# A gather kernel whose GpSimd queue swaps its waits on TensorE for a fill of an unused buffer

## The chip, the cores and the metric

The kernel runs on one core of one Trainium2 chip. The metric is device time in microseconds (us) of one launch; lower is better. Engines are named as in the profile: PE is TensorE (matmul), PEld its weight loads, DVE is VectorE, ACT is ScalarE, POOL is GpSimd, SP is SyncE. L490 is line 490 of the kernel.

## What is computed

A graph with 3125 nodes of 128 features and 103125 edges, sorted by destination, goes through two passes over the edges with a dense stage between them. Cut to what matters:

```python
# pass 1: attention over edges, 4 heads of 32
q, k, v = x @ Wq.T + bq, x @ Wk.T + bk, x @ Wv.T + bv
alpha = sum(q[dst] * k[src], -1) / sqrt(32)
a = segment_softmax(alpha, dst)
conv = segment_sum(a[:, :, None] * v[src], dst) + x @ Wskip.T + bskip
# dense stage: output projection, layer norms, MLP 128 -> 512 -> 128
x = layernorm(x + block(conv))
# pass 2: messages weighted by an MLP of the edge length
w = mlp(radial(edge_weight))                  # (edges, 4, 32)
ss, vv = (s @ W_up0)[src], (v @ W_up1)[src]   # from the new x
messages = products of w, ss, vv and the unit edge vector
x = layernorm(x + segment_sum(messages, dst) @ W_out / 16)
```

## The kernel before

The edges are cut into tiles of 128 and the tiles into 202 groups of four (the last group has two). Both passes loop over the groups `q = 0..201`. Each engine has its own instruction queue, written out by hand, and the queues meet only at semaphores.

Node rows come from tables in DRAM: `kv_tab` (keys and values, 256 floats a row) in pass 1, `up_tab` (128 floats a row) in pass 2. The rows that the 128 edges of a tile need are fetched by one indirect DMA, whose descriptors GpSimd generates from a column of `src_col`. So POOL issues four indirect DMAs a group, L490 in pass 1 and L508 in pass 2, into a ring of 16 groups (`kvr`, `upr`, `RING = 16`). In pass 1 the first four groups (`XQ = 4`) take another route: L473 gathers rows of `x` itself, and TensorE multiplies them.

In pass 1 TensorE picks the queries of a group with one-hot matmuls (`queries`, L559, semaphore `qe_ready`), VectorE multiplies them with the keys (L1106) and reduces to scores; every batch of up to 8 groups then goes through a softmax chain, and some 12 groups later the values are weighted (`weigh`, L1125, `msg_ready`) and summed per destination by one-hot matmuls (`sums`, L570, `sum_ready`).

In pass 2 TensorE runs the edge MLP for two groups at a time (L723, L729), the weights of a group (`edge_weights`, L737 and L740, `w_mm`); VectorE forms the messages from the gathered rows (L1427 to L1443, the first of which waits for the rows; `g_used` marks the rows as used); TensorE sums them per destination (`sum_quad`, L751, `sum2_ready`) and VectorE adds the sums to `acc` (L1412).

POOL waits for the other engines at several places. For room in the ring it waits, from group 16, on `msg_ready` or `g_used` of the group 16 back. Beside that it waits at the border of each group from `q = 6` for TensorE's work on a group shortly before (`qe_ready`, `w_mm`), and ahead of the third tile of a group for TensorE's sums (`sum_ready`, `sum2_ready`). Between the passes it fills `acc` with zeros (L496, 128 x 6656 float32).

SP's queue loads the windows of the query table, and for every batch the rows `dst_lanes` and `ends`, each with a semaphore of its own, on which VectorE waits in `chain`, step 0.

Of the kernel before, what the change touches and what calls it, by code (L numbers as in the profile page):

```python
# [14 lines left out]
P = 128  # L15
F32 = mybir.dt.float32
BF16 = mybir.dt.bfloat16
# [10 lines left out]
QT = 4  # L28
QC = QT * P
NQ = -(-E // (P * QT))  # L30
# [11 lines left out]
XQ = 4  # L42
# [32 lines left out]
def steps_at(q):  # L75

    for b in range(BATCHES):
        if 0 <= q - STOPS[b] < CHAIN:
            return b, [n for n in (2 * (q - STOPS[b]), 2 * (q - STOPS[b]) + 1) if n < 7]
    return None, []  # L80
# [21 lines left out]
def real_tiles(q):  # L102
    return range(min(QT, REAL - QT * q))
# [20 lines left out]
def weigh_slot(j):  # L124
    return WEIGH_SLOTS[j]
# [17 lines left out]
def build(nc, a, out):  # L143
    with ExitStack() as ctx:
        def sb(name, shape, dt=F32):
            return ctx.enter_context(nc.sbuf_tensor(name, shape, dt))

        def sem(name):
            return ctx.enter_context(nc.semaphore(name))
# [16 lines left out]
        weights = sb("weights", [P, W_N])  # L166
# [8 lines left out]
        rows = sb("rows", [P, RING * QT * 2 * D])  # L175
# [20 lines left out]
        ends = sb("ends", [P, 2, 2, H * HS], I32)  # L196
# [6 lines left out]
        carry = sb("carry", [P, H])  # L203
        sum_states = sb("sum_states", [P, 2, 3])
        flag = sb("flag", [P, 2])
        centring = sb("centring", [P, P])
        xb = sb("xb", [P, TABLE_TILES, D])
        row_vecs = sb("row_vecs", [P, 6, D])
# [10 lines left out]
        def wt(off, n=P):  # L219
# [53 lines left out]
        tb = hotf[:, 13 * QC:13 * QC + 512].rearrange("p (b t f) -> p b t f", b=4, t=QT)  # L273
        hot2 = hotT[:]

        ld = {k: sem("ld_" + k) for k in ("w", "graph", "const", "src", "r", "attr", "b2", "weights", "lanes", "ends", "dense", "rows")}
        xt_mm, xt_sb, xkv_mm, xkv_sb = sem("xt_mm"), sem("xt_sb"), sem("xkv_mm"), sem("xkv_sb")
        far_in, emb_out = slot_sems("far_in", 2), slot_sems("emb_out", 2)
        ld_x = slot_sems("ld_x", 4)
# [8 lines left out]
        qe_ready, prod_ready, score_ready = sem("qe_ready"), sem("prod_ready"), sem("score_ready")  # L288
# [6 lines left out]
        msg_ready, sum_ready, acc_zero, acc_step = (  # L295
            sem("msg_ready"), sem("sum_ready"), sem("acc_zero"), sem("acc_step"))
# [11 lines left out]
        h1_mm, h1_sb, h2_mm, h2_sb, w_mm = sem("h1_mm"), sem("h1_sb"), sem("h2_mm"), sem("h2_sb"), sem("w_mm")  # L308
        hot2_ready, u_ready, vy_ready, t1_ready, t2_ready, msgs_ready, g_used = (
            sem("hot2_ready"), sem("u_ready"), sem("vy_ready"), sem("t1_ready"), sem("t2_ready"), sem("msgs_ready"), sem("g_used"))  # L310
        sum2_ready, acc2_step, acc2_zero = sem("sum2_ready"), sem("acc2_step"), sem("acc2_zero")
        fin_mm, fin_sb, fin_ready, fin_out = sem("fin_mm"), sem("fin_sb"), sem("fin_ready"), sem("fin_out")

        pairs = [range(2 * g, min(2 * g + 2, TABLE_TILES)) for g in range(-(-TABLE_TILES // 2))]
# [35 lines left out]
        def _(sp):  # L350
# [27 lines left out]
            def batch_rows(b):  # L378
                if b:
                    sp.wait_ge(mask_ready, 4 * b - 2)  # L380
                sp.dma_start(dst_lanes[:], a["dst_lanes"][b * P:(b + 1) * P, :]).then_inc(ld["lanes"], 16)
                sp.dma_start(ends[0:1].rearrange("p k a n -> p (k a n)"), a["tile_ends"][b:b + 1, :]).then_inc(ld["ends"], 16)

            def emb_cols(i):
                return i * EC, min(EC, GE - i * EC)
# [15 lines left out]
            for q in range(NQ):  # L401
# [4 lines left out]
                if q == 3:  # L406
                    batch_rows(0)
                    sp.dma_start(yvec[:], a["attr_col"]).then_inc(ld["attr"], 16)
                    sp.dma_start(b2f[0:1, 0, :], a["mlp_b2"]).then_inc(ld["b2"], 16)
                    sp.wait_ge(r_ready, 2)  # L410
                    sp.dma_start(r_far.rearrange("(p n) -> p n", p=P), r_col).then_inc(r_out, 16)
# [17 lines left out]
                if q + 1 in STOPS[1:-1]:  # L429
                    batch_rows(STOPS.index(q + 1))  # L430
                if q == NQ - 8:
                    for i in range(2):
                        sp.wait_ge(emb_out[i], 16 * len(range(i, EMB_STEPS, 2)))
                    sp.dma_start(weights[:], a["weights"]).then_inc(ld["weights"], 16)
            batch_rows(BATCHES - 1)

            for j in range(NCH):
# [24 lines left out]

        @block.gpsimd
        def _(pool):
            pool.wait_ge(ld["src"], 16)
            for q in range(XQ):
                for k in range(QT):
                    t = q * QT + k
                    if k % 2 == 0 and 1 <= t // 2 <= 3:
                        pool.wait_ge(q_sb, t)  # L470
                    if k % 2 == 0 and t // 2 >= 4:
                        pool.wait_ge(kv_sb, 3 * (t // 2) - 11)
                    nc.gpsimd.indirect_dma_start(  # L473
                        xg[:, q, k, :], None, a["x_tab"],
                        bass.IndirectOffsetOnAxis(src_col[:, t:t + 1].bitcast(U32), 0)).then_inc(rows_in[q], 16)
            for s in range(8):
                pool.wait_ge(kv_out[s], 16 * len(range(s, len(pairs), 8)))
            for q in range(XQ, NQ):
                if q == 12:
                    pool.wait_ge(q_out, 16 * len(fours))  # L480
                if q >= RING:
                    pool.wait_ge(msg_ready, q - RING + 1)
                if q >= 6:
                    pool.wait_ge(qe_ready, q - 1)
                for k in real_tiles(q):
                    t = q * QT + k
                    summed = len([j for j in range(NQ) if weigh_slot(j) <= q - 3])
                    if k == 2 and summed:
                        pool.wait_ge(sum_ready, summed)
                    nc.gpsimd.indirect_dma_start(  # L490
                        kvr[:, q % RING, k, :], None, kv_tab,
                        bass.IndirectOffsetOnAxis(src_col[:, t:t + 1].bitcast(U32), 0)).then_inc(rows_in[q % RING], 16)

            pool.wait_ge(conv, NCH)
            pool.wait_ge(u1_sb, NCH)
            nc.gpsimd.memset(acc[:], 0.0).then_inc(acc2_zero, 1)  # L496
            for b in range(2):
                pool.wait_ge(up_out[b], 16 * len(range(b, NCH, 2)))
            for q in range(NQ):
                if q >= RING:  # L500
                    pool.wait_ge(g_used, q - RING + 1)
                if q >= 6:
                    pool.wait_ge(w_mm, q - 1)
                for k in real_tiles(q):
                    t = q * QT + k
                    if k == 2 and q >= 6:
                        pool.wait_ge(sum2_ready, QT * (q - 2))
                    nc.gpsimd.indirect_dma_start(  # L508
                        upr[:, q % RING, k, :], None, up_tab,
                        bass.IndirectOffsetOnAxis(src_col[:, t:t + 1].bitcast(U32), 0)).then_inc(rows_in[q % RING], 16)  # L510
# [492 lines left out]
        def _(dve):  # L1003
# [16 lines left out]
            for g, tiles in enumerate(fours):  # L1020
                n = len(tiles)
# [4 lines left out]
            for g, tiles in enumerate(pairs):  # L1026
                n = len(tiles)
# [116 lines left out]
            def chain(b, step):  # L1144
# [1 line left out]
                after, following = same[:, P:0:-1], masks[:, P:0:-1]  # L1146
                first_sums = tile_sum[0:1, 0, :].rearrange("p (h t) -> p h t", h=H)[:, :, 0]
                if step == 0:
                    dve.wait_ge(ld["lanes"], 16 * (b + 1))
                    dve.wait_ge(ld["ends"], 16 * (b + 1))  # L1150
                    if b:
                        dve.wait_ge(total_ready, 6 * b)
                    v.tensor_tensor(same[:], dst_lanes[:, 1:P + 2], dst_lanes[:, 0:P + 1], ALU.is_equal).then_inc(mask_ready, 1)
                    if b:
                        dve.wait_ge(row_ready, 4 * b)
                    v.tensor_tensor(row_same[0:1], ends[0:1, :, 0, :], ends[0:1, :, 1, :], ALU.is_equal).then_inc(mask_ready, 1)
                    dve.wait_ge(mask_ready, 4 * b + 1)
                    v.tensor_scalar(masks[:], same[:], 0.5, 2 * BIG, ALU.subtract, ALU.mult).then_inc(mask_ready, 1)
                    dve.wait_ge(mask_ready, 4 * b + 2)
                    v.tensor_scalar(row_masks[0:1], row_same[0:1], 0.5, 2 * BIG, ALU.subtract, ALU.mult).then_inc(mask_ready, 1)  # L1160
                    dve.wait_ge(mask_ready, 4 * b + 3)
                    dve.wait_ge(scr_mm, b + 1)
                    v.tensor_tensor_scan(fw[:], masks[:, 0:P], turned_scores, -BIG, ALU.min, ALU.max).then_inc(local_ready, 1)
                    v.tensor_tensor_scan(bw[:, ::-1], following, turned_scores[:, ::-1], -BIG, ALU.min, ALU.max).then_inc(local_ready, 1)
# [62 lines left out]
            for q in range(LAST_SLOT):  # L1227
                b, steps = steps_at(q)
# [3 lines left out]
                for n in range(max(len(adding), len(weighing), 1)):  # L1232
                    j = adding[n] if n < len(adding) else None
# [21 lines left out]
                for step in steps[1:]:  # L1255
                    chain(b, step)
# [158 lines left out]
            for q in range(NQ):  # L1415
                b = q % 2
# [3 lines left out]
                w = ps[:, 2 + b, :].rearrange("p (t f) -> p t f", t=QT)  # L1420
# [170 lines left out]
```

## Time and profile before

| | |
|---|---|
| time, median of 3 runs | 2244.11 us (2243.99 to 2246.9) |
| the profiled execution's own time | 2251.18 us |
| its span, first to last instruction | 2249.4 us |
| mean granted TensorE clock | 0.843 |
| busy: PE, DVE, POOL, ACT | 1705.5, 1726.2, 1548.0, 1265.7 us |
| POOL's indirect DMAs, pass 1 (L490) and pass 2 (L508) | 790 and 806 |

The busy times are sums over the span; which engine sets the time of a stage is read from what it waits for in that stage. Register, branch and semaphore instructions are not counted as busy. The granted clock is given as a share of full speed: 1.0 is 2.4 GHz, 0.5 is 1.2 GHz.

### The profile page before, as it was taken

The numbers are of one execution on the slowest core, as the hardware profiler recorded it, in microseconds if no ns is written. First come the engines' busy times: TensorE is split into PE (matmuls) and PEld (weight loads), VectorE is DVE, ScalarE is ACT, GpSimd is POOL, SyncE is SP. The second block draws the span as 40 slices with busy tenths as digits, with TensorE's granted clock in tenths as the row PEclk, the third lists the DMA queues.
The fourth block names the chain that finished last, engine by engine and source line by source line (L and its number), as shares of the span: only waits on it lengthen the run. The fifth ranks groups of instructions, "written<-read, shape, count | busy, mean of one in ns | idle before, by whom it ended". The sixth has DMA issues, their size and how long they took to land. (4 is left out here: it accounts for less than half of the span.)

```text
span 2249.4 us, 37859 instructions
## 1 busy us (share of the span) xinstructions
PE 1705.5 (76%) x9754; PEld 1302.2 (58%) x9754; DVE 1726.2 (77%) x4978; ACT 1265.7 (56%) x3062; POOL 1548.0 (69%) x1617
## 2 busy tenths in 40 slices
PE   5566676666666666766488888888888898888886
PEld 5455666565565565655465656555555565565665
DVE  4767787777776777768686888888888888888887
ACT  1467766666667666666365444544444444455444
POOL 4777777777777777775014777777777777777772
PEclk9676767767667777767698999999999999999998
DMA  9687776766767676674001222222222222222221
GB/s 290 175 244 206 198 191 184 198 189 193 199 178 203 191 193 195 180 208 123 1 21 46 57 57 57 57 57 55 57 56 56 57 56 57 57 57 57 55 56 50
DMA packets 242691, 270.81 MB, mean 120 GB/s; under 512 B 46236, under 2 KB 201970, under 8 KB 241964
## 3 DMA queue, kind: packets, MB, share of 16 engines
q0 software_dynamic: 64224, 157.52, 25.8%
q1 hardware_dynamic: 173980, 105.40, 16.5%
q10 hardware_dynamic: 4272, 5.48, 0.7%
q8 instruction: 80, 1.31, 0.2%
q14 instruction: 135, 1.11, 0.2%
HBM read 256.06 MB, written 12.15 MB: 119 GB/s over the span
## 5 line engine op out<-in xcount | busy, mean ns | idle before, releaser
L508 POOL DMA_INDIRECT rows<-up_tab,src_col x806 | 767.7, 952 | 266.4 <-issue 236.2
L490 POOL DMA_INDIRECT rows<-kv_tab,src_col x790 | 758.8, 961 | 256.2 <-issue 219.8
L751 PE MATMUL ps<-hotT,rows 128*128 128x128 f32 x3232 | 427.4, 287 | 126.3 <-DVE rows L1443 126.1
L751 PEld LDWEIGHTS ps<-hotT,rows 128*128 128x128 f32 x3232 | 391.7, 198 | 200.1 <-DVE rows L1443 198.9
L559 PE MATMUL ps<-qwin,hotT 128*128 128x128 f32 x1616 | 319.6, 362 | 122.6 <-DVE work L1106 67.1
L1412 DVE TENSOR_TENSOR acc<-acc,ps 128x256 f32 x808 | 339.3, 420 | 95.3 <-DVE acc L1412 40.5
L570 PE MATMUL ps<-hots,msg 128*128 128x128 f32 x1616 | 326.2, 366 | 71.9 <-DVE msg L1125 57.9
L559 PEld LDWEIGHTS ps<-qwin,hotT 128*128 128x128 f32 x1616 | 290.2, 269 | 143.8 <-ACT hotT L824 78.6
L570 PEld LDWEIGHTS ps<-hots,msg 128*128 128x128 f32 x1616 | 285.2, 266 | 107.7 <-DVE msg L1125 93.3
L1106 DVE TENSOR_TENSOR work<-ps,rows 128x512 f32<-128x512 f32 x202 | 138.7, 686 | 192.4 <-issue 129.7
L804 ACT ACTIVATE hotT<-consts,nrel 128x128 f32<-128x128 f32 x808 | 255.5, 389 | 5.1 <-PE ps L751 5.1
L804 ACT ACTIVATE hots<-consts,nrel 128x128 f32<-128x128 f32 x808 | 255.6, 386 | 3.4 <-PE ps L570 3.3
L1142 DVE TENSOR_TENSOR acc<-acc,ps 128x128 f32 x808 | 227.4, 281 | 38.4 <-DVE acc L1142 2.3
L822 ACT ACTIVATE hotT<-rel,consts 128x512 f32<-128x512 bf16 x202 | 144.1, 713 | 159.4 <-DMA qwin<-q_tab 159.1
L740 PE MATMUL ps<-weights,rows 128*128 128x256 f32 x808 | 230.3, 408 | 0.0
L966 ACT ACTIVATE rows<-ps,vecs 128x512 f32<-128x512 f32 x101 | 69.4, 687 | 263.5 <-PE ps L723 263.5
L972 ACT ACTIVATE rows<-ps,vecs 128x512 f32<-128x512 f32 x101 | 69.4, 687 | 239.2 <-PE ps L729 239.2
L740 PEld LDWEIGHTS ps<-weights,rows 128*128 128x128 f32 x808 | 137.9, 190 | 99.0 <-issue 88.3
L1427 DVE TENSOR_TENSOR rows<-rows,yvec 128x384 f32<-128x384 f32 x202 | 115.8, 573 | 97.2 <-DMA rows<-up_tab,src_col 96.0
L1116 DVE TENSOR_REDUCE alpha<-work 128x16 f32<-128x512 f32 x202 | 137.5, 681 | 0.6 <-issue 0.3
L1125 DVE TENSOR_TENSOR msg<-rows,ps 128x512 f32<-128x512 f32 x202 | 136.5, 677 | 0.8 <-PE ps L570 0.8
L807 ACT ACTIVATE hotT<-hotT 128x512 f32<-128x512 f32 x202 | 127.3, 630 | 6.4
(176 smaller groups left out, 2141.6 us busy)
## 6 DMA issues: line engine op xcount, KB each, us to landing
qwin<-q_tab SPq DMA_DIRECT2D x808, 64.0 KB
rel<-rel_far SPq DMA_DIRECT2D x202, 128.0 KB
rows<-up_tab,src_col POOLq DMA_INDIRECT x806
rows<-kv_tab,src_col POOLq DMA_INDIRECT x790
rows<-emb_rows SPq DMA_DIRECT2D x202, 16.0 KB
weights<-r_far SPq DMA_DIRECT2D x25, 128.0 KB, 3.8
emb_rows<-weights SPq DMA_DIRECT2D x25, 128.0 KB
kv_tab<-rows ACTq DMA_DIRECT2D x12, 256.0 KB, 5.9
```

Source lines behind the costliest of these rows:

```text
L490: nc.gpsimd.indirect_dma_start(kvr[:, q % RING, k, :], None, kv_tab, bass.IndirectOffsetOnAxis(src_col[:, t:t + 1].bitcast(U32), 0)).then_ ...
L508: nc.gpsimd.indirect_dma_start(upr[:, q % RING, k, :], None, up_tab, bass.IndirectOffsetOnAxis(src_col[:, t:t + 1].bitcast(U32), 0)).then_ ...
L559: mm = pe.matmul(ps[:, 1 + q % 2, k * P:(k + 1) * P], hotT[:, q % TURNS, k, :], qwin[:, q % 4, k, :], start=True, stop=True)
L570: mm = pe.matmul(ps[:, 4 + j % SUMS, k * P:(k + 1) * P], msg0[:, j % 3, k, :], hot_of[:, j % HOTS, k, :], start=True, stop=True)
L740: mm = pe.matmul(to[:, k], h2s[:, u, (2 * half + k) * P:(2 * half + k + 1) * P], wt(W_M2, 2 * P).rearrange("p (s f) -> p s f", s=2), start ...
L751: mm = pe.matmul(ps[:, 4 + 2 * (q % 2) + k // 2, (2 * (k % 2) + m) * P:(2 * (k % 2) + m + 1) * P], left[:, q % 2, k, :], hot2[:, q % 2, k, ...
L804: op = nc.scalar.activation(to[:, k, :], iota, ACT.Square, bias=nrel[:, q * QT + k:q * QT + k + 1])
L822: nc.scalar.activation(to, rel[:, q % RELS, :], ACT.Square, bias=consts[:, K_NEGP:K_NEGP + 1]).then_inc(squareT_ready, 1)
L1106: v.tensor_tensor(work[:, q % 2, :].rearrange("p (t f) -> p t f", t=QT), ps[:, 1 + q % 2, :].rearrange("p (t f) -> p t f", t=QT), kvr[:, q ...
L1116: v.tensor_reduce(to, work[:, q % 2, :].rearrange("p (t h c) -> p t h c", t=QT, h=H), AX.X, ALU.add).then_inc(score_ready, 1)
L1142: v.tensor_tensor(to, to, ps[:, 4 + j % SUMS, k * P:(k + 1) * P], ALU.add).then_inc(acc_step, 1)
L1412: v.tensor_tensor(to, to, ps[:, 4 + 2 * (q % 2) + k // 2, (k % 2) * 256:(k % 2) * 256 + 256] .rearrange("p (m f) -> p m f", m=2), ALU.add) ...
```

## The change

POOL no longer waits on `qe_ready` and `sum_ready` in pass 1, nor on `w_mm` and `sum2_ready` in pass 2. In their place a function `rest` stands once at the border of a group: a fill of one partition of a new buffer `idle` (1024 bf16 elements, read by nobody) with zeros, on POOL's own queue. Each fill but the first waits for the fill before it (`rested`). It is called for `q = 5..201` in pass 1 and `q = 1..201` in pass 2. The waits for room in the ring stay. So that a semaphore is left for `rested`, the loads of `dst_lanes` and `ends` now raise one semaphore, and VectorE waits once for both.

```diff
+        idle = sb("idle", [P, 1024], BF16)
...
-                sp.dma_start(ends[0:1].rearrange("p k a n -> p (k a n)"), a["tile_ends"][b:b + 1, :]).then_inc(ld["ends"], 16)
+                sp.dma_start(ends[0:1].rearrange("p k a n -> p (k a n)"), a["tile_ends"][b:b + 1, :]).then_inc(ld["lanes"], 16)
...
+            idles = [0]
+
+            def rest():
+                if idles[0]:
+                    pool.wait_ge(rested, idles[0])
+                nc.gpsimd.memset(idle[0:1, :], 0.0).then_inc(rested, 1)
+                idles[0] += 1
+
...
-                if q >= 6:
-                    pool.wait_ge(qe_ready, q - 1)
+                if q > XQ:
+                    rest()
                 for k in real_tiles(q):
                     t = q * QT + k
-                    summed = len([j for j in range(NQ) if weigh_slot(j) <= q - 3])
-                    if k == 2 and summed:
-                        pool.wait_ge(sum_ready, summed)
...
-                if q >= 6:
-                    pool.wait_ge(w_mm, q - 1)
+                if q:
+                    rest()
                 for k in real_tiles(q):
                     t = q * QT + k
-                    if k == 2 and q >= 6:
-                        pool.wait_ge(sum2_ready, QT * (q - 2))
...
-                    dve.wait_ge(ld["lanes"], 16 * (b + 1))
-                    dve.wait_ge(ld["ends"], 16 * (b + 1))
+                    dve.wait_ge(ld["lanes"], 32 * (b + 1))
```

## Rows read from the trace of the kernel before

**Rows 1.** The page's first part, busy us (share of span) x instructions.
```profile
PE 1705.5 (76%) x9754; PEld 1302.2 (58%) x9754; DVE 1726.2 (77%) x4978; ACT 1265.7 (56%) x3062; POOL 1548.0 (69%) x1617
```
**Rows 2.** The page's fourth part, chain that ended last, by engine.
```profile
POOL 25%; issue 11%; PE 6%; DVE 3%; DMA 2%; ACT 0%; DVEq 0%; POOLq 0%; SPq 0%; ACTq 0%
```
**Rows 3.** Groups on POOL, pass 1 from 60 us: busy, mean ns, idle before.
```profile
L490 POOL DMA_INDIRECT rows<-kv_tab,src_col x781 | 749.6, 960 | 241.1 <-issue 211.6 <-PE ps L559 18.9 <-PE ps L570 6.1
```
**Rows 4.** The same in pass 2, from 1250 to 2213 us.
```profile
L508 POOL DMA_INDIRECT rows<-up_tab,src_col x767 | 730.3, 952 | 233.7 <-issue 224.9 <-PE ps L740 6.4 <-PE ps L751 2.4
```
**Rows 5.** Waits of POOL, whole span: us in total, times, longest.
```profile
POOL rows L508 <- issue: 236.2, 775, 0.3
...
POOL rows L490 <- PE ps L559: 25.6, 58, 6.8
```
**Rows 6.** Timeline of POOL's indirect DMAs: start us, us, [idle before, releaser].
```profile
18.09 0.94 POOL L473 DMA_INDIRECT acc<-in_x_tab,src_col  x1 [9.60 <-DVE rows L1023]
19.33 0.95 POOL L473 DMA_INDIRECT acc<-in_x_tab,src_col  x1 [0.30 <-issue]
...
59.01 0.94 POOL L490 DMA_INDIRECT rows<-kv_tab,src_col  x1 [6.77 <-PE ps L559]
...
1049.72 0.95 POOL L490 DMA_INDIRECT rows<-kv_tab,src_col  x1 [0.30 <-issue]
...
1201.73 0.95 POOL L508 DMA_INDIRECT rows<-up_tab,src_col  x1 [21.12 <-DMA up_tab<-exb]
```
**Rows 7.** Both passes as windows: busy us (x), granted clock, DMA share, GB/s.
```profile
59.00:1050.00 991.00, 659.27 (x4210) 574.58 (x4210) 745.86 (x2019) 657.47 (x1596) 749.87 (x782) 0.71 0.70 195
...
1250.00:2214.00 964.00, 843.19 (x4416) 568.94 (x4415) 786.58 (x2301) 476.10 (x1153) 730.26 (x768) 0.98 0.22 56
```
**Rows 8.** Waits of VectorE in pass 2, 1300 to 2200 us.
```profile
DVE rows L1427 <- DMA rows<-up_tab,src_col: 79.0, 159, 1.7
```
**Rows 9.** Timeline of POOL's fills.
```profile
0.26 0.10 POOL L1581 MEMSET const-float32-0.0<- 128x1 f32 x1 [0.26 <-issue]
0.28 0.10 POOL L1581 MEMSET const-float32-1.0<- 128x1 f32 x1
...
1174.96 5.64 POOL L496 MEMSET acc<- 128x6656 f32 x1 [124.30 <-DVE rows L1321]
```
**Rows 10.** Three fills of VectorE, groups by shape: busy, mean ns.
```profile
L1011 DVE MEMSET ones<- 128x128 bf16 x1 | 0.2, 165 | 0.0
...
L1010 DVE MEMSET flag<- 128x1 f32 x1 | 0.1, 59 | 0.0
...
L1258 DVE MEMSET acc<- 128x3328 f32 x1 | 2.8, 2832 | 0.6 <-issue 0.6
```
**Rows 11.** Timeline of VectorE: the two instructions that released POOL.
```profile
17.12 0.69 DVE L1023 TENSOR_TENSOR rows<-ps,bqkv 128x512 f32<-128x512 f32 x1 [1.48 <-PE ps L524]
...
1174.55 0.28 DVE L1321 TENSOR_TENSOR rows<-ps,acc 128x128 f32<-128x128 f32 x1
```
**Rows 12.** Timeline of PE early in pass 2, at both levels of its clock.
```profile
1204.82 2.08 PE L729 MATMUL ps<-rows,weights 128*128 128x512 f32 x2 [0.78 <-ACT rows L966]
...
1208.69 0.63 PE L737 MATMUL ps<-b2rep,ones 3*128 3x512 bf16 x1
1209.25 2.08 PE L740 MATMUL ps<-weights,rows 128*128 128x256 f32 x4
...
1240.60 2.05 PE L751 MATMUL ps<-hotT,rows 128*128 128x128 f32 x16 [0.31 <-DVE rows L1443]
1242.58 1.12 PE L723 MATMUL ps<-rows,weights 16*128 16x512 f32 x2
1243.54 0.38 PE L737 MATMUL ps<-b2rep,ones 3*128 3x512 bf16 x1
1243.85 1.13 PE L740 MATMUL ps<-weights,rows 128*128 128x256 f32 x4
1246.07 3.68 PE L751 MATMUL ps<-hotT,rows 128*128 128x128 f32 x16 [1.09 <-DVE rows L1443]
```

More of the change, by code:

```diff
@@ L274, in build @@
         hot2 = hotT[:]
-        ld = {k: sem("ld_" + k) for k in ("w", "graph", "const", "src", "r", "attr", "b2", "weights", "lanes", "ends", "dense", "rows")}
+        ld = {k: sem("ld_" + k) for k in ("w", "graph", "const", "src", "r", "attr", "b2", "weights", "lanes", "dense", "rows")}
         xt_mm, xt_sb, xkv_mm, xkv_sb = sem("xt_mm"), sem("xt_sb"), sem("xkv_mm"), sem("xkv_sb")
@@ L310, in build @@
             sem("hot2_ready"), sem("u_ready"), sem("vy_ready"), sem("t1_ready"), sem("t2_ready"), sem("msgs_ready"), sem("g_used"))
-        sum2_ready, acc2_step, acc2_zero = sem("sum2_ready"), sem("acc2_step"), sem("acc2_zero")
+        sum2_ready, acc2_step, acc2_zero, rested = sem("sum2_ready"), sem("acc2_step"), sem("acc2_zero"), sem("rested")
         fin_mm, fin_sb, fin_ready, fin_out = sem("fin_mm"), sem("fin_sb"), sem("fin_ready"), sem("fin_out")
```

## The prediction

> **What bounds the kernel now.** I read the busy shares first. They mislead: POOL stands at 69%, below DVE's 77% and PE's 76%, and looks as if it had a third of its time to spare [rows 1]. The chain that ended last says otherwise: POOL has 25% of it and "issue" 11%, more than all the other engines together [rows 2]. So the second question is what POOL does in its idle third. Its groups, stage by stage, answer it. In pass 2 there are 767 indirect DMAs of 952 ns with 233.7 us idle before them, which is 0.305 us before each one, and 224.9 us of that is "issue", a wait for nothing that the profile shows [rows 4]. In pass 1 it is 960 ns and 241.1 / 781 = 0.309 us [rows 3]. The list of POOL's waits has the same thing as a constant: 775 times in pass 2, never longer than 0.3 us [rows 5].
>
> The third view tells whether those 0.30 us are slack. At 18.09 us, with the queues empty after 9.6 us of idleness, one gather starts and the next follows at 19.33 [rows 6]. That is the same step of 1.25 us as in the middle of either pass. Nothing that is busy there could have held the second one back, so the step belongs to POOL's work on an indirect DMA: 0.95 us shown and 0.30 us not shown. It doesn't depend on the bytes either: rows of 256 floats (960 ns) and of 128 floats (952 ns) cost the same [rows 3, 4].
>
> POOL is therefore full in both passes. A group of four gathers takes it 4 x 1.25 = 5.0 us. Pass 1 makes its 782 gathers from 59.01 to 1050.7 us, 991.7 us [rows 6], which is 1.268 each. Pass 2 makes 767 in 730.3 + 233.7 = 964.0 us, 1.257 each [rows 4]. Everybody else waits for the rows: VectorE's first product of a group waited 159 times for the gather in pass 2 [rows 8], and PE is busy for 659 of 991 us in pass 1, for 843 of 964 in pass 2 [rows 7].
>
> **The change part by part.**
>
> *The waits that go.* What they cost today is POOL's idle time beyond 0.302 us a gather. Pass 1: 241.1 - 781 x 0.302 = 5.2 us, and at group 6 one start that waited 6.77 us for TensorE and would have come 6.5 us sooner [rows 3, 6]. Pass 2: 233.7 - 767 x 0.302 = 2 us, in which no wait for TensorE was longer than the constant; I count 0. Where a wait is listed with 0.3 us, TensorE's signal came inside the unseen part of the gather and held nothing up. So 5.2 + 6.5 = 11.7 us can come back and no more. The ring's waits, on the group 16 back, stay; they bound how far POOL could run ahead, but an engine that is full has no use for room to run ahead.
>
> *The fills that come.* Pass 1 has q = 5 to 201, 197 of them; pass 2 has q = 1 to 201, 201; together 398, each in POOL's in-order queue ahead of the group's first gather. No row has a fill of 1024 bf16 on one partition, so it is bounded from the two fills that POOL makes. One element takes 0.10 us; 6656 float32 elements a partition take 5.64 us [rows 9]. The slope is (5.64 - 0.10) / 6655 = 0.833 ns an element, and 1024 of them take 0.85 + 0.10 = 0.95 us. The number of partitions shouldn't matter, since the 6656 are elements of each of 128 partitions side by side; the type is the open point. VectorE's fills speak for no change with the type: one element takes 59 ns, 128 bf16 take 165 and 3328 float32 take 2832, so bf16 adds 106 / 127 = 0.83 ns an element and float32 2773 / 3327 = 0.83 [rows 10]. Were it a matter of bytes, the fill would take 0.43 + 0.10 = 0.53 us.
>
> *The step around the fill.* A gather starts 0.28 us after VectorE's instruction that released it ended (17.81 to 18.09), the big fill 0.13 us after (1174.83 to 1174.96) [rows 6, 9, 11]. So about half of the 0.30 us is the gather's own start, which stays in front of the gather, and the fill needs less. The small fills at 0.26 and 0.28 us overlap in their spans of 0.10 [rows 9], so a fill's tail needn't hold up what follows. The added step is then between 0.15 + 0.88 + 0.15 - 0.30 = 0.88 us (half of the gap on either side) and 0.05 + 0.95 + 0.30 - 0.30 = 1.00. I take 0.95 us. The outer bounds are 0 (all of it beside other work) and 0.95 + 0.30 = 1.25 us (a whole second gap); a price near the middle is what the nearest rows say, since they have POOL run one long instruction after another.
>
> *The fill's own wait*, on the fill before, is for something that ended some 5 us ago: nothing. *The joined semaphore* of `dst_lanes` and `ends` costs nothing: VectorE waited for both loads before too, and SP still starts the next pair only after VectorE has used this one.
>
> *Cover.* There is none, which is the point: POOL is what the others wait for. Where the group grows from 5.0 to 5.95 us, DVE, ACT and PE get 0.95 us more of idle time.
>
> *The sum.* 398 x 0.95 = 378 us, less 11.7: +366 us. The profiled execution took 2251.2 us, 1.8 us around its span of 2249.4; with the change it would be 2617. The median of the runs is 2244.1, 7 us under the profiled one, so the forecast there is 2610 us, 16% slower.
>
> **The rivals.**
>
> *The fill is hidden* (the other side). POOL's spans overlap at the small fills [rows 9], so if a gather's descriptors are mostly made by one part of POOL and the fill by another, the fill could run inside a step of 1.25 us. Then only the 11.7 us count: 2244 - 12 = 2232 us, 0.5% faster. It decides where the added step falls below 11.7 / 398 = 0.03 us. Against it: the gathers themselves don't overlap, at 1596 chances. The Trainium skill speaks for this rival in GPSIMD Engine Reference, Instruction dispatch: each of the eight cores starts the next instruction when its own share of the last is done. The same page says that a pair of these cores makes the descriptors, and the fill's one partition belongs to the first core; if that one is the slower of the pair, nothing is hidden, and no run here shows which it is. 13%.
>
> *The fill is about half as dear*, by bytes (0.53 us), or with the gather's start-up hidden behind it (0.95 - 0.30 = 0.65): 398 x 0.53 - 12 = +199 and 398 x 0.65 - 12 = +247 us, 2443 to 2491 us. For it: no row has a bf16 fill of POOL longer than one element. VectorE's bf16 row, whose value is 1, speaks against it [rows 10]. The Trainium skill, VectorE: DVE Perf Modes, Zero memsets can be issued as uint32, has a fill take one cycle an element whatever the type, which agrees with that row, and says that a zero fill of bf16 can be issued as half as many 4-byte words. 15%.
>
> *A second gap*: the fill adds its span and another 0.30 us, 398 x 1.25 - 12 = +486, 2730 us. 9%.
>
> *TensorE becomes the bound in pass 2.* With 0.95 us more idle in each group, its clock may fall more often. After 1.09 us of idleness at 1246.07 the 16 matmuls of a group's sums took 3.68 us instead of 2.05, at 1.2 GHz instead of 2.4 [rows 12]. With such a fall in every group it needs 1.12 + 0.38 + 1.13 + 3.68 = 6.31 us, 0.36 more than POOL's 5.95: 201 x 0.36 = +72, 2682 us. At the lower level throughout it would be 2.08 + 0.63 + 2.08 + 3.68 = 8.5 us. Against it: an engine that is late has no idle time, and over pass 2 the granted clock is 0.98 [rows 7]; with the waits gone POOL also gathers on for up to 16 groups. 8%.
>
> **How the numbers follow.** The forecast has 55% and its own range 398 x (0.85 to 1.05) - 12, so 2570 to 2650 us. The range for 8 in 10 takes in the half-dear fill and TensorE's case, 2430 to 2690 us (78%), and leaves out the hidden fill and the second gap. About 0.2%, 4.5 us, is what a measurement of this kernel tells from no change. Only the hidden fill can end on the faster side or level: 8% faster, 3% same; 89% slower.
>
> **What would show it.** In the profile after: 398 fills of about 0.95 us on POOL; four gathers and a fill in 5.95 us, in both passes; gathers still of 0.95 us with 0.30 before them; no POOL wait on L559, L570, L740, L751; PE's and DVE's idle time up by POOL's new work; pass 1 longer by some 175 us, pass 2 by some 190. Fills of 0.53 us or a first gather with less than 0.30 before it would show the cheaper cases; a granted clock in pass 2 well under 0.98 together with POOL waits on the ring (`g_used`) would show TensorE's. The forecast is wrong if gathers keep their step of 5.0 us a group with the fills between them.

## The result, and the profile after

The changed kernel takes 2568.6 us (median of 8 runs, 2566.8 to 2572.8) where the kernel before takes 2244.8 us (2244.0 to 2250.6): slower, ratio 1.1439, 95% interval 1.1426 to 1.1452. The profiled execution has a span of 2570.2 us, 320.8 more than before; the steps below are measured against that.

The page's first part, its fourth (the chain that ended last) and POOL's groups over the whole span, of the changed kernel, against [rows 1 to 4]:

```profile
PE 1846.1 (72%) x9754; PEld 1420.8 (55%) x9754; DVE 1728.8 (67%) x4978; ACT 1266.1 (49%) x3062; POOL 1940.7 (76%) x2015
...
POOL 38%; issue 8%; DVE 1%; ACT 0%; PE 0%; POOLq 0%; DMA 0%; DVEq 0%; ACTq 0%
...
L512 POOL DMA_INDIRECT rows<-up_tab,src_col x806 | 790.2, 980 | 235.9 <-issue 186.5 <-POOL idle L471 30.2 <-DMA up_tab<-exb 19.2
L496 POOL DMA_INDIRECT rows<-kv_tab,src_col x790 | 756.5, 958 | 218.5 <-issue 188.1 <-POOL idle L471 30.3
L471 POOL MEMSET idle<- 1x1024 bf16 x398 | 374.6, 941 | 0.1
```

POOL has 398 instructions more, the fills, and they stand in the chain. VectorE's and ScalarE's busy times are those of before within 3 us. POOL's share rose to 76% only, and it is still what everybody waits for.

The timeline of one group in pass 2 shows the new step (POOL, with two of VectorE's multiplies and TensorE's sums, of the changed kernel):

```profile
1803.55 0.94 POOL L471 MEMSET idle<- 1x1024 bf16 x1
1804.65 0.95 POOL L512 DMA_INDIRECT rows<-up_tab,src_col  x1 [0.16 <-POOL idle L471]
1805.04 0.56 DVE L1430 TENSOR_TENSOR rows<-rows,yvec 128x384 f32<-128x384 f32 x1 [1.30 <-DMA rows<-up_tab,src_col]
...
1805.91 0.95 POOL L512 DMA_INDIRECT rows<-up_tab,src_col  x1 [0.30 <-issue]
...
1806.78 0.56 DVE L1443 TENSOR_TENSOR rows<-rows,yvec 128x384 f32<-128x384 f32 x1
...
1807.16 0.99 POOL L512 DMA_INDIRECT rows<-up_tab,src_col  x1 [0.30 <-issue]
...
1807.59 3.35 PE L755 MATMUL ps<-hotT,rows 128*128 128x128 f32 x14 [1.47 <-DVE rows L1446]
...
1808.45 0.94 POOL L512 DMA_INDIRECT rows<-up_tab,src_col  x1 [0.30 <-issue]
1809.40 0.94 POOL L471 MEMSET idle<- 1x1024 bf16 x1
1810.50 0.95 POOL L512 DMA_INDIRECT rows<-up_tab,src_col  x1 [0.16 <-POOL idle L471]
```

Two things are to be seen. The fill starts the moment the fourth gather's span ends (1808.45 + 0.94 = 1809.39, 1809.40), and behind it the gap to the next gather is 0.16 us, not 0.30. So a fill adds 0.94 + 0.16 - 0.30 = 0.80 us to POOL's step. And the third gather, at 1807.16, took 0.99 us instead of 0.94: it started while VectorE's L1443 was under way. Gathers of pass 2 now take 980 ns on the mean, where they took 952 [rows 4].

The ends of the passes, from the last gather of pass 1, the first of pass 2 and the last of pass 2 (timeline of POOL, changed kernel):

```profile
1194.14 0.95 POOL L496 DMA_INDIRECT rows<-kv_tab,src_col  x1 [0.31 <-issue]
...
1341.68 0.95 POOL L512 DMA_INDIRECT rows<-up_tab,src_col  x1 [19.20 <-DMA up_tab<-exb]
...
2535.87 1.01 POOL L512 DMA_INDIRECT rows<-up_tab,src_col  x1 [0.30 <-issue]
```

Pass 1's last gather starts 144 us later than before, pass 2's first 140 us later [rows 6]. The rest, 181 us, came in pass 2. By terms of POOL's queue over the span: the fills 374.6; 398 gaps of 0.30 that became 0.16, -56; gathers of pass 2 longer by 790.2 - 767.7 = +22.5 (767.7 was their busy time on the page of before), of pass 1 -2; the rest of the idle time ahead of the gathers, the waits of before among it, -12; together about 327. The stage between the passes and the end gave back another 5.

TensorE's windows, both passes of the changed kernel (columns as in [rows 7]):

```profile
59.00:1200.00 1141.00, 732.26 (x4264) 636.48 (x4263) 757.74 (x2039) 666.23 (x1620) 926.81 (x973) 0.65 0.61 169
1330.00:2533.00 1203.00, 963.36 (x4632) 661.23 (x4633) 824.55 (x2432) 506.62 (x1227) 975.05 (x1004) 0.91 0.18 48
```

Its granted clock fell from 0.71 to 0.65 and from 0.98 to 0.91, and its work grew longer by that: in the group above, after 1.47 us of idleness, the sums ran at 1.2 GHz (granted clock 0.50 over these 3.35 us). It cost nothing, since POOL didn't wait for it: the list of POOL's waits no longer has a matmul, nor a wait on the ring, and VectorE waits longer for the gathers than before, 254.9 us in 186 waits between 1400 and 2500 us [rows 8].

### The profile page after: what moved, and what is told of

Same layout as the page of the kernel before. It is cut to its first block and busy times, and to the rows that moved or that the text cites. A ratio compares the mean times of both kernels' runs of the same rounds, so it can differ in the third digit from the quotient of the medians.

```text
span 2570.2 us, 38256 instructions
## 1 busy us (share of the span) xinstructions
PE 1846.1 (72%) x9754; PEld 1420.8 (55%) x9754; DVE 1728.8 (67%) x4978; ACT 1266.1 (49%) x3062; POOL 1940.7 (76%) x2015
## 3 DMA queue, kind: packets, MB, share of 16 engines
q0 software_dynamic: 64224, 157.52, 22.5%
## 5 line engine op out<-in xcount | busy, mean ns | idle before, releaser
L512 POOL DMA_INDIRECT rows<-up_tab,src_col x806 | 790.2, 980 | 235.9 <-issue 186.5
L755 PE MATMUL ps<-hotT,rows 128*128 128x128 f32 x3232 | 487.9, 313 | 234.9 <-DVE rows L1446 234.3
L755 PEld LDWEIGHTS ps<-hotT,rows 128*128 128x128 f32 x3232 | 449.5, 222 | 309.6 <-DVE rows L1446 308.7
L563 PE MATMUL ps<-qwin,hotT 128*128 128x128 f32 x1616 | 349.9, 387 | 168.2 <-DVE work L1110 149.5
L563 PEld LDWEIGHTS ps<-qwin,hotT 128*128 128x128 f32 x1616 | 316.0, 290 | 196.4 <-issue 140.7
L574 PE MATMUL ps<-hots,msg 128*128 128x128 f32 x1616 | 357.3, 391 | 66.3 <-DVE msg L1129 58.2
L471 POOL MEMSET idle<- 1x1024 bf16 x398 | 374.6, 941 | 0.1
L574 PEld LDWEIGHTS ps<-hots,msg 128*128 128x128 f32 x1616 | 311.9, 288 | 104.8 <-DVE msg L1129 97.1
```

What stands on the lines that cost most here:

```text
L471: nc.gpsimd.memset(idle[0:1, :], 0.0).then_inc(rested, 1)
L512: nc.gpsimd.indirect_dma_start(upr[:, q % RING, k, :], None, up_tab, bass.IndirectOffsetOnAxis(src_col[:, t:t + 1].bitcast(U32), 0)).then_ ...
L563: mm = pe.matmul(ps[:, 1 + q % 2, k * P:(k + 1) * P], hotT[:, q % TURNS, k, :], qwin[:, q % 4, k, :], start=True, stop=True)
L574: mm = pe.matmul(ps[:, 4 + j % SUMS, k * P:(k + 1) * P], msg0[:, j % 3, k, :], hot_of[:, j % HOTS, k, :], start=True, stop=True)
L755: mm = pe.matmul(ps[:, 4 + 2 * (q % 2) + k // 2, (2 * (k % 2) + m) * P:(2 * (k % 2) + m + 1) * P], left[:, q % 2, k, :], hot2[:, q % 2, k, ...
```

## The experiments

Theory: POOL is full, so whatever its queue gets is paid in full. Rivals: the time comes from the loss of the waits or from TensorE's clock; a fill has another price (bytes, a fixed cost, partly hidden). Times differ somewhat from chip to chip (the kernel before took 2265 us beside the first four runs and 2243 to 2245 beside the others), so ratios are to the kernel before on the same chip. Diffs are against the changed kernel.

**Neither fills nor waits.**

```diff
-                if q > XQ:
-                    rest()
...
-                if q:
-                    rest()
```

> Neither fills nor the waits on TensorE at groups; the waits for room in the ring stay. Theory (POOL is full, each fill adds its 0.94 us and 0.16 us after it, and takes the place of one gap of 0.30 us, so 0.80 us): without fills only the 11.7 us of the removed waits are left, 2245 - 12 = 2233 us, ratio 0.995; gathers keep their step of 1.25 us. Rival (the waits paced POOL, and part of the 324 us came from their loss: gathers running ahead, or TensorE's clock): over 2245, ratio above 1.000.

Measured: 2257.0 us, ratio 0.9964 (0.9952 to 0.9977). The waits hid nothing and were worth 8 us, so the fills, with what they do to the gathers, cost all of the 324 us and these 8 as well. Run again beside the last experiment:

> Neither fills nor waits, once more beside the next run. Theory: ratio 0.995 to 0.997, as before, with the stretch of pass 2's gathers deciding within that.

Measured: 2237.2 us, ratio 0.9968 (0.9957 to 0.9979). The two profiles differ by 2258.1 - 2239.8 = 18.3 us of span, and 17.3 of it are the gathers of pass 2 (first run, then second):

```profile
L508 POOL DMA_INDIRECT rows<-up_tab,src_col x806 | 784.2, 973 | 266.3 <-issue 245.4 <-DMA up_tab<-exb 20.9
```
```profile
L508 POOL DMA_INDIRECT rows<-up_tab,src_col x806 | 766.9, 952 | 264.5 <-issue 245.3 <-DMA up_tab<-exb 19.2
```

**Both fills and waits.**

```diff
+                if q >= 6:
+                    pool.wait_ge(qe_ready, q - 1)
                 if q > XQ:
                     rest()
...
+                if q >= 6:
+                    pool.wait_ge(w_mm, q - 1)
                 if q:
                     rest()
```

(and the two waits ahead of the third tile put back.)

> The fills and all the waits of before together. Theory: with the fills POOL is later than TensorE at each group, so the waits find their signals already there: the changed kernel's 2569 us, up to 12 us more if the early waits of pass 1 still bite (2569 to 2581). Rival (the loss of the waits cost something): clearly under 2569 us.

Measured: 2566.9 us, ratio 1.1340 (1.1322 to 1.1357) on the chip whose kernel before took 2265 us; the changed kernel wasn't run there. The absolute time is 2 us under the lower end that was named, which by itself, across two chips, shows little. The two profiles show more. One wait still bites, ahead of group 6's fill:

```profile
POOL idle L471 <- PE ps L572: 5.9, 1, 5.9
```

No other wait on TensorE is longer than 0.3 us. And the gathers of pass 2 were stretched less than in the changed kernel, 780.7 us busy against 790.2, which covers the 5.9. So the lost waits account for none of the longer time.

**Half the elements, and half the elements in the same bytes.**

```diff
-                nc.gpsimd.memset(idle[0:1, :], 0.0).then_inc(rested, 1)
+                nc.gpsimd.memset(idle[0:1, 0:512], 0.0).then_inc(rested, 1)
```

> Fills of 512 instead of 1024 bf16 elements. Theory: 0.833 ns an element, the fill is 0.51 us, 398 x 0.427 = 170 us less than the changed kernel: 2399 us, give or take 30 for gathers that are stretched more or less often. Rival (the cost of a fill is mostly fixed: another instruction of POOL between gathers): 2500 us or more.

```diff
-        idle = sb("idle", [P, 1024], BF16)
+        idle = sb("idle", [P, 512], F32)
```

> Fills of 512 float32 elements: the bytes of the changed kernel, half of its elements. Theory (a fill takes its elements, not its bytes): as with 512 bf16, 2399 us. Rival (bytes): the changed kernel's 2569 us.

Measured: 2388.4 us, ratio 1.0550 (1.0534 to 1.0566), and 2387.8 us, ratio 1.0543 (1.0526 to 1.0560). POOL's fills of the two:

```profile
L471 POOL MEMSET idle<- 1x512 bf16 x398 | 205.0, 515 | 0.1
```
```profile
L471 POOL MEMSET idle<- 1x512 f32 x398 | 205.0, 515 | 0.1
```

Elements count, bytes don't: 941 - 515 = 426 ns for 512 elements, 0.832 ns each, the slope of the big fill [rows 9]. Over the kernel with neither on the same chip the half fill costs 131 us; 398 x (0.515 + 0.16 - 0.30) = 149, less 11 for gathers of pass 2 that were stretched less (773.6 us busy instead of 784.2), is 138. Most of the other 7 us lies in the gaps: POOL's idle time ahead of its gathers is 61 us less than in the kernel with neither, where 398 x 0.14 is 56.

**One element.**

```diff
-                nc.gpsimd.memset(idle[0:1, :], 0.0).then_inc(rested, 1)
+                nc.gpsimd.memset(idle[0:1, 0:1], 0.0).then_inc(rested, 1)
```

> Fills of one element, the waits of before left out. Theory (the gather's start-up is 0.16 us after any fill): each fill adds 0.09 + 0.16 - 0.30 = -0.05 us, so 398 x -0.05 = -20 us against the kernel with neither fills nor waits, ratio 0.988 to the kernel before. Rival (the gather's start-up is 0.30 us, and 0.14 of it ran behind the long fill): +0.09 us each, ratio about 1.010.

Measured: 2235.5 us, ratio 0.9969 (0.9959 to 0.9979), the ratio of neither fills nor waits. Both expectations missed: a fill of one element costs nothing. Its timeline (POOL, pass 2) shows why:

```profile
1603.88 0.95 POOL L512 DMA_INDIRECT rows<-up_tab,src_col  x1 [0.30 <-issue]
1604.82 0.09 POOL L471 MEMSET idle<- 1x1 bf16 x1
1605.14 0.94 POOL L512 DMA_INDIRECT rows<-up_tab,src_col  x1 [0.22 <-POOL idle L471]
```

0.09 + 0.22 is 0.31 us, hardly more than the 0.30 between two gathers, in which there is room for a very short fill. By these rows a fill of 0.09 us costs 0.01, one of 0.515 costs 0.38 and one of 0.941 costs 0.80: for the two long ones the price is the length less some 0.14 us. Why the gap behind the shortest is 0.22 us and not 0.16 the runs don't show.

**All 128 partitions.**

```diff
-                nc.gpsimd.memset(idle[0:1, :], 0.0).then_inc(rested, 1)
+                nc.gpsimd.memset(idle[:], 0.0).then_inc(rested, 1)
```

> Fills of 1024 bf16 elements on all 128 partitions instead of one. Theory (a fill takes its elements per partition, side by side): the changed kernel's ratio, 1.144 to 1.148. Rival (the partitions cost too, or a fill on one partition is partly beside the gathers' descriptor work): longer.

Measured: 2577.4 us, ratio 1.1475 (1.1456 to 1.1494), as the changed kernel in its repeat below (1.1478). Its fills take 970 ns instead of 941, and its gathers of pass 2 were stretched 10 us less, which cancels the 398 x 0.029 = 11.5 us.

**Fills in pass 2 alone.**

```diff
-                if q > XQ:
-                    rest()
```

> Fills in pass 2 only, no waits on TensorE at groups in either pass. Theory (each fill adds 0.80 us to a queue that is full, in either pass): 201 x 0.80 = 161, with about 30 for stretched gathers of pass 2 and 8 to 12 less for the waits: 180 us over the kernel before, ratio 1.080. Rival (most of the 324 us came from one pass, through TensorE's clock in pass 2): ratio 1.10 or more, or 1.05 or less.

Measured: 2422.7 us, ratio 1.0792 (1.0774 to 1.0810), 178 us over the kernel before: 201 x 0.80 = 161, and 24.5 for gathers of pass 2 that were stretched (792.2 us busy against 767.7), less the 7.5 of the waits. What is left to the changed kernel in its repeat (1.1478) is 0.0686, or 154 us, for the 197 fills of pass 1, where 197 x 0.80 is 158. Both passes pay by the number of their fills.

**What stretches the gathers of pass 2.** Three runs on one chip: the changed kernel, the fill moved, and VectorE's inputs changed.

> The changed kernel again, unchanged, beside the next three on one chip. Both theories: ratio 1.144 to the kernel before, or a little less on a chip whose kernel before is slower, as in the first four runs (2265 us).

Measured: 2575.2 us, ratio 1.1478 (1.1459 to 1.1497); gathers of pass 2 at 989 ns.

```diff
-                if q > XQ:
-                    rest()
                 for k in real_tiles(q):
                     t = q * QT + k
+                    if k == 2 and q > XQ:
+                        rest()
```

(and the same in pass 2.)

> The same fills, ahead of the third gather of a group instead of the first. Both theories: the fills still add 398 x 0.80 = 318 us. In the changed kernel the second and third gathers of a group in pass 2 take 985 and 1042 ns instead of 945, some 28 us in all. Theory (a gather is held up at its start by a VectorE instruction with two inputs in SBUF that is under way): the gathers now meet other VectorE instructions, so the stretch moves to another place and size: the mean of pass 2 goes either towards 945 ns (28 us less than the changed kernel) or, where the second gather meets the first multiply of the next group, up to 1040 (50 us more). Rival (the fill slows the gathers behind it): the stretch moves with the fill, to the fourth and first gathers, mean 980 ns, same time as the changed kernel.

Measured: 2575.7 us, ratio 1.1483 (1.1464 to 1.1503); gathers of pass 2 at 990 ns. (The last group has no third tile, so there are 396 fills instead of 398.) Time and mean came out as the rival had them, the same as in the changed kernel, and not as the theory had. But the place is not the rival's: over the timeline of the 806 gathers the third of a group takes 1.12 us on the mean, and the first, second and fourth 0.94 to 0.95. In the changed kernel it was the second and third. So neither the gather behind the fill as such (there the first, unstretched) nor the two after it are meant; it is the one that meets VectorE (moved fill, timeline):

```profile
1809.74 0.94 POOL L471 MEMSET idle<- 1x1024 bf16 x1
...
1810.58 0.55 DVE L1443 TENSOR_TENSOR rows<-rows,yvec 128x384 f32<-128x384 f32 x1
1810.84 1.11 POOL L512 DMA_INDIRECT rows<-up_tab,src_col  x1 [0.16 <-issue]
```

The deciding run takes away what VectorE does there:

```diff
-                v.tensor_tensor(vyb, vv, y, ALU.mult).then_inc(vy_ready, 1)
                 dve.wait_ge(w_mm, q + 1)
+                v.tensor_tensor(vyb, w[:, :, 32:64].unsqueeze(2).to_broadcast([P, QT, 3, 32]), vv, ALU.mult).then_inc(vy_ready, 1)
...
-                v.tensor_tensor(tb[:, 2 * b], vyb[:, :, 0], vyb[:, :, 1], ALU.add).then_inc(t1_ready, 1)
+                v.tensor_tensor(tb[:, 2 * b], w[:, :, 0:32], vyb[:, :, 1], ALU.add).then_inc(t1_ready, 1)
...
-                                ub[:, b].unsqueeze(2).to_broadcast([P, QT, 3, 32]), y, ALU.mult)
+                                w[:, :, 32:64].unsqueeze(2).to_broadcast([P, QT, 3, 32]), y, ALU.mult)
```

(and the second addition, L1441, in the same way; `w` lies in PSUM.)

> The changed kernel, but the four VectorE instructions of pass 2 that read two operands from SBUF read one of them from PSUM instead, in the same sizes and order; the messages are then other numbers than the reference's. Theory (two SBUF inputs of VectorE hold up a gather at its start): no gather of pass 2 over 1 us, mean 945 ns, 28 us less than the changed kernel, so 2541 us where that takes 2569. Rival (the fill slows the gathers behind it): mean stays at 980 ns and the time within 5 us of the changed kernel.

Measured: 2540.8 us, ratio 1.1328 (1.1309 to 1.1347), 34 us less than the changed kernel beside it. POOL's gathers, and one that starts inside L1443 as before:

```profile
L512 POOL DMA_INDIRECT rows<-up_tab,src_col x806 | 762.1, 946 | 237.6 <-issue 186.5 <-POOL idle L471 30.2 <-DMA up_tab<-exb 20.9
...
1805.56 0.55 DVE L1443 TENSOR_TENSOR rows<-ps,yvec 128x384 f32<-128x384 f32 x1
1805.78 0.94 POOL L512 DMA_INDIRECT rows<-up_tab,src_col  x1 [0.30 <-issue]
```

796.7 us in the changed kernel's repeat against 762.1 here is 34.6 us, the whole difference. It isn't that the gathers no longer meet these instructions: 280 of the 806 started at least 0.05 us into one of the four, with 0.17 us of it or more to come, and no gather of pass 2 took more than 0.96 us. The fill itself slows no gather.

**A kernel meant to beat both**: neither fills nor waits, and one of the four instructions with two SBUF inputs taken out of the gathers' way without changing the result (diff against the kernel with neither).

```diff
-                v.tensor_tensor(ub[:, b], w[:, :, 32:64], ss, ALU.mult).then_inc(u_ready, 1)
+                v.tensor_tensor(w[:, :, 32:64], w[:, :, 32:64], ss, ALU.mult).then_inc(u_ready, 1)
...
-                                ub[:, b].unsqueeze(2).to_broadcast([P, QT, 3, 32]), y, ALU.mult)
+                                w[:, :, 32:64].unsqueeze(2).to_broadcast([P, QT, 3, 32]), y, ALU.mult)
```

> Neither fills nor waits, and VectorE writes the product of the weights and the gathered scalars back over the weights in PSUM, so that the later multiply with the unit vectors reads one operand from SBUF and one from PSUM. Theory (two SBUF inputs of VectorE hold up a gather at its start): gathers that meet this multiply are no longer stretched; as the kernel with neither has most of its stretch at the first multiply of a group, up to 5 us less than that kernel, ratio 0.993 to 0.997 to the kernel before. Rival (PSUM makes VectorE slower, and VectorE sets the pace): longer than the kernel with neither.

Measured: 2237.7 us, ratio 0.9963 (0.9950 to 0.9976): faster than the kernel before by 0.4%, and not to be told from the kernel with neither (0.9968 beside it). Its gathers of pass 2 took 764.6 us where those of the kernel with neither took 766.9, about half of the up to 5 us that the theory allowed.

## Why the prediction was right, and where it was off

**That POOL is full** although it shows 69% busy, that nothing covers a fill, and that both passes pay: shown, by the runs with neither (0.9964), both (1.134) and fills in pass 2 alone (1.0792).

**The waits are worth 11.7 us**: 7 to 8 us were measured on two chips, of the right order. The early start of group 6 is real. What was missed is the ring: the prediction gave a full engine no use for room to run ahead, but without the waits POOL ran into the ring's end in pass 1, where a wait on `msg_ready` was never longer than 0.3 us before (kernel with neither, first run):

```profile
POOL rows L494 <- DVE msg L1125: 8.0, 15, 1.8
```

That is 8.0 - 15 x 0.30 = 3.5 us beyond the constant, and 11.7 - 3.5 = 8.2.

**The fill takes 0.95 us, by elements, whatever the type and the partitions**: 0.941 us; 512 float32 elements as long as 512 bf16; 128 partitions 0.03 us more than one. The cheaper rival by bytes is out. The Trainium skill's sentence in VectorE: DVE Perf Modes, Zero memsets can be issued as uint32, one cycle an element whatever the type, stands for VectorE. GpSimd's fills here agree with it in that the type doesn't count (515 ns for 512 elements of either), and no half-as-long form of the zero fill appeared (1024 elements in the trace, 941 ns).

**The added step of 0.88 to 1.00 us** is the step that failed in size: it is 0.80. I had put half of the gather's gap, 0.15 us, in front of the fill, and between half and all of it behind. In fact the fill starts as soon as the gather's span ends, 0.00 to 0.01 us later, and 0.16 us stay behind it. Against the 0.95 taken that is 398 x 0.15 = 60 us too much. The rival with the whole gap hidden behind the fill (0.65) was about half true: 0.14 of the 0.30 us is. By passes, 175 and 190 us were forecast; pass 1 grew by 144, and pass 2, from its first gather's start to its last one's, by 182.

**That gathers keep their 0.95 us** failed the other way: gathers of pass 2 took 980 ns, +22.5 us, from meeting VectorE. Neither the sum nor a rival had it. The two misses, 60 too much and 22 too little, make up 38 of the 41 us by which the forecast is high: 2610 against 2568.6, inside the range and 1.4 us under the likeliest case's own range of 2570 to 2650. That they offset each other in part is luck.

**The rivals.** The hidden fill: nothing over the 0.14 us is hidden. A fill on other partitions alone wasn't tried, so the prediction's question which part of POOL is the slower stays open. The second gap: the gap behind a fill is smaller, not another one. TensorE: its clock did fall, as that rival had it, from 0.98 to 0.91 in pass 2; but not in every group: PE was busy for 963 of the 1203 us, 4.8 of the 5.9 us that a group of pass 2 took, and POOL never waited for it there.

**What stays open:** why the kernel before took 20 us longer on the first chip. For the kernel with neither, the gathers' stretch in pass 2 accounts for it (17.3 of 18.3 us); of the kernel before there is no profile on that chip.

## What to carry to other kernels

An engine whose idle time is the same constant before each instruction, and whose step is the same with everything else idle, is full, whatever its busy share says; work added to its queue is paid almost in full, and taking away waits that always find their signal gives next to nothing. Price an added instruction by the step from start to start, since the gap of the instruction behind it partly changes owner. Where a queue of indirect gathers sets the pace, look at which VectorE instructions with two SBUF inputs run while a gather starts.

## What the runs showed of the hardware

A gather of pass 2 is held up at its start by a VectorE instruction with both inputs in SBUF that is under way, and only until that ends. In the rows above, the gather at 1807.16 met L1443, which ended at 1807.34, and took 0.05 us longer; the one at 1810.84 with the moved fill met one that ended at 1811.13, 0.17 us longer. One more of each kernel, changed and before (timelines):

```profile
1605.21 0.55 DVE L1443 TENSOR_TENSOR rows<-rows,yvec 128x384 f32<-128x384 f32 x1
1605.35 1.23 POOL L512 DMA_INDIRECT rows<-up_tab,src_col  x1 [0.30 <-issue]
```
```profile
1705.18 0.56 DVE L1427 TENSOR_TENSOR rows<-rows,yvec 128x384 f32<-128x384 f32 x1 [0.36 <-DMA rows<-up_tab,src_col]
1705.24 1.32 POOL L508 DMA_INDIRECT rows<-up_tab,src_col  x1 [0.30 <-issue]
```

L1443 ended 0.41 us after that gather's start, which took 0.29 longer; L1427 0.50 us after, 0.38 longer. In all four the stretch is what was left of VectorE's instruction some 0.12 us after the gather's start. The same sum, 0.945 us and what is left 0.12 us after the start of an instruction that began at least 0.03 us ahead of the gather, gives the time of all but one of the changed kernel's 806 gathers of pass 2 within 0.05 us. Where the two start together, the gather isn't stretched, and VectorE's instruction is longer instead, here 0.33 us where it otherwise takes 0.28 (changed kernel):

```profile
1604.10 0.33 DVE L1434 TENSOR_TENSOR rows<-rows 128x128 f32<-128x128 f32 x1
1604.11 0.94 POOL L512 DMA_INDIRECT rows<-up_tab,src_col  x1 [0.30 <-issue]
```

The Trainium skill, SBUF — State Buffer, Who interferes with whom, has the rule: a VectorE instruction with two SBUF inputs contends with a GpSimd instruction that reads SBUF, and the later one waits in full. The traces agree where the gather is the later one. Where VectorE's instruction is, it waited some 0.05 us and not for the 0.94 us of the gather. The run with one input from PSUM (946 ns, no stretched gathers) shows the cause. Why it costs one kernel 35 us and another 6 is the phase: VectorE starts a group when the last gather of it lands, so the same gather of each group meets the same instruction, and a fill of another length or at another place moves the meeting. So does a small shift of the landing. In the kernel with neither, the first multiply of a group started 2.48 us (median) after the start of the group's last gather in the first run and 2.54 us in the second, and the second gather of the next group starts 2.50 us after it: of the 202 second gathers 55 took over 1 us in the first run, 10 in the second.
